# Self-attention: the value products of both heads at the end of a slot, their sums at the start of the next

**Profile.** How to read it: one execution, slowest core, us unless ns; L and a number is a source line. 1 busy time by engine, 2 the same in 40 slices (tenths; PEclk the granted TensorE clock), 3 DMA queues, 4 the chain that set the end, 5 groups by cost and what they waited for, 6 DMA issues and landing times.

```text
span 3221.9 us, 80365 instructions
## 1 busy us (share of the span) xinstructions
PE 3077.0 (96%) x25640; PEld 2904.5 (90%) x25640; DVE 2570.2 (80%) x6090; ACT 2385.6 (74%) x7928; POOL 2203.9 (68%) x2686
## 2 busy tenths in 40 slices
PE   7999999999999999999999999999999999999898
PEld 6888899998898899999888889999888899999776
DVE  5778888877788788877788878887788888887677
ACT  5777788855777788864778778873788778883555
POOL 6767767777777767777776766777777766777211
PEclk9999999999999999999999999999999999999999
DMA  2000001101000001101100001100100001110200
GB/s 98 14 13 13 7 22 37 32 24 39 21 13 7 13 17 36 32 24 32 34 7 13 7 18 30 39 22 28 39 14 9 11 14 29 32 34 27 80 14 14
DMA packets 94534, 81.15 MB, mean 25 GB/s; under 512 B 76864, under 2 KB 80960, under 8 KB 94272
## 3 DMA queue, kind: packets, MB, share of 16 engines
q1 hardware_dynamic: 92400, 76.23, 8.5%
q10 hardware_dynamic: 1872, 1.62, 0.2%
HBM read 55.26 MB, written 2.10 MB: 18 GB/s over the span
## 4 chain that ended last, share of the span: by engine, by line
PE 70%; ACT 9%; issue 7%; DVE 7%; POOL 4%; DMA 1%; ACTq 0%; POOLq 0%; SPq 0%; DVEq 0%
PE sc L555 7%; PE pj L264 6%; PE pt L538 5%; PE pj L265 4%; PE pj L266 4%; PE pv L264 4%; PE pv L266 3%; PE pv L265 3%; PE po L264 3%; PE pt L937 3%; PE po L265 3%; PE po L266 3%; PE pv L528 3%; PE sc L264 3%; PE sc L266 3%
## 5 line engine op out<-in xcount | busy, mean ns | idle before, releaser
L787 POOL TENSOR_TENSOR prob<-prob,rsum 128x512 f32<-128x512 f32 x512 | 535.5, 1046 | 381.7 <-DVE rsum L695 381.6
L629 ACT ACTIVATE prob<-sc,nmax 128x256 f32<-128x256 f32 x1024 | 477.3, 476 | 220.9 <-DVE nmax L690 220.7
L699 DVE TENSOR_TENSOR ptl<-pt,pth 128x512 fp32r<-128x512 f32 x512 | 352.9, 689 | 139.4 <-ACT pth L615 131.2
L776 POOL TENSOR_TENSOR otl<-otr,oth 128x256 fp32r<-128x256 f32 x512 | 378.2, 739 | 40.2
L690 DVE TENSOR_REDUCE nmax<-sc 128x2 f32<-128x512 f32 x512 | 351.1, 686 | 65.4 <-PE sc L555 57.5
L771 POOL TENSOR_TENSOR oth<-otr,ones 128x256 fp32r<-128x256 f32 x512 | 342.1, 668 | 53.1 <-DVE otr L709 51.1
L615 ACT ACTIVATE pth<-pt 128x512 fp32r<-128x512 f32 x512 | 306.5, 599 | 94.8 <-PE pt L538 86.9
L1021 ACT ACTIVATE prob<-sc,nmax 128x77 f32<-128x77 f32 x1024 | 318.5, 324 | 17.6 <-DVE nmax L1072 10.2
L538 PE MATMUL pt<-ident,prob 128*128 128x128 f32 x2048 | 311.6, 275 | 16.0 <-POOL prob L787 10.2
L528 PE MATMUL pv<-pth,vhl 128*128 128x256 f32 x1024 | 301.9, 317 | 20.2 <-DVE otr L709 13.3
L264 PE MATMUL pj<-hTh,w0h 128*128 128x256 f32 x1024 | 316.2, 309 | 3.7 <-DVE hTl L371 3.7
(11 more groups left out here) (283 smaller groups left out, 12270.3 us busy)
## 6 DMA issues: line engine op xcount, KB each, us to landing
staged<-in_wts SPq DMA_DIRECT2D x83, 512.0 KB, 3.6
kbk<-w0h SPq DMA_DIRECT2D x192, 39.0 KB, 2.0
kbk<-w0l SPq DMA_DIRECT2D x192, 39.0 KB, 2.0
landed<-in_wts SPq DMA_DIRECT2D x11, 512.0 KB, 6.1
kbk<-w1h SPq DMA_DIRECT2D x64, 39.0 KB, 2.0
kbk<-w1l SPq DMA_DIRECT2D x64, 39.0 KB, 2.0
out_y<-otr SPq DMA_DIRECT2D x8, 256.0 KB, 2.1
xres<-in_x SPq DMA_DIRECT2D x1, 1536.0 KB, 9.5
```

What stands on the lines that cost most here:

```text
L629: last = act.activation(prob[:, j, q * S:(q + 1) * S], sc[j][:, q * S:(q + 1) * S], ACT.Exp, bias=nmax[:, j, q:q + 1], accum_out=psums[:, ...
L699: dve.tensor_tensor(ptl[:, j, :], pt[j][:, :], f(pth[:, j, :]), ALU.subtract).then_inc(a_pl, 1)
L776: pool.tensor_tensor(otl[:, m, :], otr[:, m, :], f(oth[:, m, :]), ALU.subtract)\
L787: pool.tensor_tensor(v, v, rsum[:, j, 0:2].unsqueeze(2).to_broadcast([P, 2, S]), ALU.mult).then_inc(a_nm, 1)
```

**Starting point.**

| | us |
|---|---|
| time, median of 3 runs | 3225.92 (3225.5 to 3227.45) |
| profiled execution, own time | 3223.76 |
| its span | 3221.9 |
| TensorE busy (PE) | 3077.0 (96%) |
| VectorE busy (DVE) | 2570.2 (80%) |
| ScalarE busy (ACT) | 2385.6 (74%) |
| GpSimd busy (POOL) | 2203.9 (68%) |

**Reference program.**

```python
def _mha(q, k, v):
    attn = softmax(einsum('bhqd,bhkd->bhqk', q, k) * SCALE, axis=-1)
    out = einsum('bhqk,bhkd->bhqd', attn, v)
    b, h, n, d = out.shape
    return out.transpose(0, 2, 1, 3).reshape(b, n, h * d)
for i in range(4):                       # x: (8, 256, 256), 16 heads of 64
    h = _ln(x, ln1_g[i], ln1_b[i])
    q, k, v = split(h @ w_qkv[i], 3)
    x = _mha(_heads(q), _heads(k), _heads(v)) @ w_sa_o[i] + b_sa_o[i] + x
    ...                                  # cross-attention over 77 rows of context, then feed-forward
...                                      # one more cross-attention at the end
```

**Modification.** TensorE no longer does the value product of head 0 right behind the transposes of head 1; both heads' products stand at the end of the slot, and the product of head 1 no longer waits for the sum of head 0. ScalarE's two copies stand at the end of its slot. VectorE's two sums are the first thing of the next slot, ahead of the row maxima, and both wait for the second copy. In slots 4 and 6 the transposes of the next slot's head 0 are no longer done early. A slot 1 of the tail is added for VectorE, since its sums moved into it.

```diff
-A_TURN_EARLY = (4, 6)
...
             def out_of(k, j):
...
-                if j == 1:
-                    pe.wait_ge(a_ot, N(k, 0))
-                elif old(k + 1):
+                if j == 0 and old(k + 1):
                     pe.wait_ge(a_ot, N(k + 1, 1))
-                elif a.l:
+                elif j == 0 and a.l:
                     pe.wait_ge(c_xr, a.l * B)
...
-            if at(1) and s - 1 not in A_TURN_EARLY:
+            if at(1):
                 turn(0)
...
             if at(1):
                 turn(1)
-                out_of(1, 0)
...
-            if new and s in A_TURN_EARLY:
-                turn(0, 0)
             if at(1):
+                out_of(1, 0)
                 out_of(1, 1)
...
             def halves_meet(k, j):
-                act.wait_ge(a_pv, N(k, j))
+                act.wait_ge(a_pv, N(k, 1))
...
             if at(1):
                 hi(1)
-                halves_meet(1, 0)
...
             if at(1):
+                halves_meet(1, 0)
                 halves_meet(1, 1)
...
             def add(k, j):
-                dve.wait_ge(a_pc, N(k, j))
+                dve.wait_ge(a_pc, N(k, 1))
...
+            if at(2):
+                add(2, 0)
+                add(2, 1)
             if new:
                 top(0)
...
             if at(1):
                 lo(1)
-                add(1, 0)
...
-            if at(1):
-                add(1, 1)
...
                 a_slot_dve(dve, a, 0, "tail", B, b0)
+                a_slot_dve(dve, a, 1, "tail", B)
```

**After the run.** Run time went up by 1.7%.

The changed kernel takes 3280.35 us, the median of its four executions, against 3225.71 us for the kernel before. One of the four took 8455.49 us, for a reason that the record does not show; the ratio leaves it out, and the median of the other three is 3279.43 us. The ratio is 1.0166 with a 95% interval of 1.0152 to 1.018. That is 53.7 us slower.

The account below looks back on a forecast made before the run. TensorE was taken to bound slots with a piece of the values, a chain from scores through exponentials to next scores slots 4 and 6. Terms +13 - 5 + 1 gave about 9 us slower: 3234 us, between 3207 and 3262 us.

Parts of the forecast that it names:

- the price of the later maxima: In slots 4 and 6, two sums standing ahead of VectorE's row maxima push those back by about 0.25 us.
- Slot 2's projection: In slot 2 the projection waits for the residual without head 0's product as filler: 28 times 0.48, 13 us slower.
- Slots 4 and 6: Next scores about 0.3 us earlier, of which 0.05 to 0.1 us stays in 64 slots: 3 to 6 us faster.
- The low part of the pair's output: Second sum reaches GpSimd later, projection asks 0.48 us sooner; fits nearly everywhere, costing 0 to 5 us in all.
- The early transposes: In slots 4 and 6, four matmuls or about 0.48 us come back ahead of the next scores.
- The case for a faster kernel: Slot 2's stall made up, 0.3 us kept in 64 slots: 19 us, about 3207 us; 0.32 for over 0.2% faster.

**Why the prediction was wrong.**

Forecast were 9 us slower, 3234 us; measured were 3280.35 us, by the ratio 53.7 us slower. The direction was right and the size six times too small.

The main cause is that the change puts a longer path ahead of VectorE's row maxima. Both value products, then both of ScalarE's copies (0.78 us), then both of VectorE's sums (0.88 us) have to be done before the maxima of the next scores start, and in the slot 2 looked at that ends 0.47 us after the scores. With the transposes and products of TensorE as before and only the copies and sums moved, the kernel took 3274.37 us, 46.6 us over the kernel before. Taken one after the other, with the early transposes out, the sum of head 0 beside that of head 1 cost 18.6 us and the copy of head 0 beside that of head 1 another 18.3 us. The maxima started 1.01 us after the first score matmul before the change and 1.49 us after it, in the mean of the slots, and VectorE's next step, the low part of head 0's probabilities, at 2.21 us instead of 1.73 us. The value products need that low part.

GpSimd, which also gets the sums later, is not the main way to the loss: with only the copies and sums moved, TensorE's weight loads waited 7.8 us for what it makes of them, against 6.6 us before the change.

**The step that failed: the price of the later maxima.** The prediction said that two sums push the maxima back by about 0.25 us, and it charged this in slots 4 and 6 only, against a gain of 0.3 us from taking ScalarE's copy of head 0 off its chain. It left out that the same copy then stands ahead of the sums, and so of the maxima. With the early transposes out and the sum of head 0 moved, the maxima started 0.31 us later, near the forecast; with the copy moved as well it was 0.52 us, and 0.48 us in the changed kernel. The delay was also in all eight slots: from 0.38 us in slot 3 to 0.77 us in slot 7, by their medians. The slots with a piece of the values had been taken for bound by TensorE, so that the delay cost nothing there. But slots 0, 1, 3, 5 and 7 grew by 0.17, 0.05, 0.12, 0.27 and 0.33 us, together 0.94 us a batch or 30 us in 32 batches, where the prediction had only 0 to 5 us for sums that reach GpSimd late.

**Slot 2's projection: right mechanism, half the size.** The prediction put a 0.48 us stall ahead of the output projection, since the product of head 0 had filled the time until VectorE empties the bank into the residual, and assumed that VectorE's work would stand where it did. The slot grew by 0.95 us, from 6.35 to 7.30 us. With the product put back alone it took 6.81 us, so 0.49 us was the missing filler, as forecast, and 0.46 us the later maxima: the residual started 3.48 us after the first score matmul instead of 3.01 us. TensorE's wait for it rose by 35.1 - 9.1 = 26 us, where 13 us had been forecast for the slot; with the product put back alone it was 17.3 us.

**Slots 4 and 6: half right.** The next scores were to come 0.3 us sooner, of which the sums would leave 0.05 to 0.1 us. Slot 6 became 0.52 us shorter and the wait of the scores for the exponentials fell from 22.0 to 0.8 us, so the copy did leave that chain. Slot 4 became 0.30 us longer, from 6.21 to 6.51 us, and its value products wait for the low part of the probabilities. With only the early transposes taken out of the kernel before it already took 6.43 us. Both slots together gave 0.22 us a batch or 7 us. That this is near the 3 to 6 us forecast is luck, since it is the rest of one gain and one loss.

**The low part of the pair's output: missed at first sight, small in the end.** The projection now asks for it 0.48 us sooner and it comes later; the weight loads wait 62.3 us for it, 191 times, where the prediction took it to fit nearly everywhere. But with the product of head 0 back this wait fell to 7.4 us and the kernel gained only 10.7 us, while the value products then waited 52.3 instead of 29.5 us for VectorE's low part of the probabilities. What TensorE waits for first is here not what sets the time.

**The early transposes: right that they matter little.** With them alone taken out of the kernel before, it lost 6.1 us, and slot 4, longer by 0.22 us in 32 batches, accounts for that. In the changed kernel they do harm: put back alone, they wait 48.1 us for the probabilities, and the time rose to 3305.16 us, 23.7 us more than the changed kernel counted against the kernel before.

**The case for a faster kernel,** which the prediction put at 3207 us, rested on slots 4 and 6 keeping the whole 0.3 us and slot 2's stall being made up. Slot 4 grew by 0.30 us and slot 2 by 0.95 us.

Moving the sums behind the maxima is no way out: with that alone the kernel took 3441.58 us, and TensorE's projection waited 201.9 us for the low part that GpSimd makes of the sums.

Why the copies and sums could not simply overlap was not tried here. The Trainium skill, "PSUM — Partial Sum Buffer", section "PSUM bank collisions raise a hardware error", says that two engines may not be in the same bank and quarter of the partitions at one time, reads of ScalarE and VectorE included. Both heads' products lie in one bank, and the kernels keep each product, copy and sum apart by semaphores; no run here shows what would happen otherwise.

**What to carry to other kernels.**

When work is gathered at a boundary between two slots, add up the whole path across that boundary, on every engine it touches, and compare it with what the next slot's first step waits for otherwise. Here two copies and two sums held the maxima back by 0.48 us in the mean slot. A step that is taken off one chain has to be looked for on the chain it is moved to. Before calling a slot bound by the matmul engine, look whether a delay on another engine is absorbed in it; here TensorE was busy for 96% of the time, and VectorE's late start still came through. And a wait that shrinks by an edit is a gain only if the next one does not grow by the same.

**What the runs showed of the hardware.**

Two of ScalarE's copies of 64x256 in a row took 0.78 us for 0.38 us each by the page, and two of VectorE's sums took 0.88 us for 0.42 us each: neighbours of this kind did not overlap. Other pairs of similar size in the same slot did, as these rows of VectorE's timeline in the changed kernel show, which start 0.33 us apart at 0.42 us each:

```profile
149.82 0.42 DVE L467 SCALAR_TENSOR_TENSOR qkl<-pj,qkh 128x256 fp32r<-128x256 f32 x1
150.15 0.42 DVE L469 TENSOR_TENSOR qkl<-pj,qkh 128x256 fp32r<-128x256 f32 x1
```

What makes the difference was not tried. The change of partitions, 64 at a time and other ones for each head, is one candidate.
